# The causal mask of the diagonal scores: a product on TensorE in place of selects on GpSimd

### What does this kernel compute?

```python
def attention(x):                       # x: 8 x 512 x 128, layer norm before
    q = rope((x @ wq).reshape(8, 512, 16, 8)); k = rope((x @ wk).reshape(8, 512, 4, 8))
    v = (x @ wv).reshape(8, 512, 4, 8)  # 4 key heads, each used by 4 query heads
    scores = einsum('bshd,bthd->bhst', q, k) / sqrt(8)
    scores = where(tril, scores, -inf)
    return einsum('bhst,bthd->bshd', softmax(scores), v).reshape(8, 512, 128) @ wo

def moe(x):                             # layer norm before
    top 4 of x @ router_w + router_b, softmax over them
    gate, up = clipped x @ gate_up_proj[e] + gate_up_bias[e]
    return sum_e score_e * (((up + 1) * gate * sigmoid(1.702 * gate)) @ down_proj[e] + down_bias[e])

x = x + attention(layernorm(x)); x = x + moe(layernorm(x))
```

### What does the change do?

The eight selects on GpSimd go. A table `mask_t` (128 x 512, bf16, -1e30 where the key is later than the query, otherwise 0) is made once on GpSimd. Each diagonal unit starts with the product of `ident_bf` with the table, into the same bank, and the score product is accumulated onto it. The products with the values wait for the exponentials instead of the selects.

```diff
 POOL_ORDER
-pw.B pw.A sel.0.0 sel.0.1 sel.1.0 sel.1.1 pad sel.2.0 sel.2.1 rs.0 sel.3.0 rs.1 sel.3.1 x2l.0 x2l.1 rs.2 x2l.2 rs.3 MN.0 MN.1
+pw.B pw.A late pad rs.0 rs.1 x2l.0 x2l.1 rs.2 x2l.2 rs.3 MN.0 MN.1 MN.2 MN.3 MN.4 MN.5 MN.6 MN.7 MN.8 MN.9 MN.10 MN.11 MN.12
...
+        mask_t = sb("mask_t", [P, NG, P], BF16)
...
+            pool.first(g.memset(mask_t[:].bitcast(F32), 0.0)).then_inc(pads, 1)
...
-            def select(t, kk):
-
-                pool.wait_ge(exp_done, UNITS.index((2 * t + kk, TILES[t], 1)) + 1)
-                diag = probs[:, slot(t, TILES[t]), kk].rearrange("p h (g q) -> p (h g) q", q=P)
-                pool.first(g.affine_select(out=diag, in_=diag, compare_op=ALU.is_ge, fill=0.0, base=0,
-                                pattern=[[0, 2 * NG], [1, P]], channel_multiplier=-1)).then_inc(causal, 1)
+            def late_keys():
+
+                pool.wait_ge(pads, 3)
+                pool.first(g.affine_select(out=mask_t[:], in_=mask_t[:], compare_op=ALU.is_ge, fill=NEG, base=0,
+                                pattern=[[0, NG], [1, P]], channel_multiplier=-1)).then_inc(causal, 1)
...
-                pe.first(mm(ps_s[:, s % SCORE_BANKS, :], Ks[:, half, kk, cols(j)], Qs[:, kk, :, cols(i)], start=True, stop=True)).then_inc(sc_mm, 1)
+                if j == i:
+                    pe.wait_ge(causal, 1)
+                    pe.first(mm(ps_s[:, s % SCORE_BANKS, :], ident_bf[:], mask_t[:], start=True, stop=False))
+                pe.first(mm(ps_s[:, s % SCORE_BANKS, :], Ks[:, half, kk, cols(j)], Qs[:, kk, :, cols(i)], start=(j != i), stop=True)).then_inc(sc_mm, 1)
...
-                if j == i:
-                    pe.wait_ge(causal, 2 * (t + 1))
-                else:
-                    pe.wait_ge(exp_done, UNITS.index((2 * t + 1, j, 1)) + 1)
+                pe.wait_ge(exp_done, UNITS.index((2 * t + 1, j, 1)) + 1)
```

More of the change, by code:

```diff
@@ L96 @@
 POOL_ORDER = """
-pw.B pw.A sel.0.0 sel.0.1 sel.1.0 sel.1.1 pad sel.2.0 sel.2.1 rs.0 sel.3.0 rs.1 sel.3.1 x2l.0 x2l.1 rs.2 x2l.2 rs.3 MN.0 MN.1
-MN.2 MN.3 MN.4 MN.5 MN.6 MN.7 MN.8 MN.9 MN.10 MN.11 MN.12 MN.13 MN.14 MN.15
+pw.B pw.A late pad rs.0 rs.1 x2l.0 x2l.1 rs.2 x2l.2 rs.3 MN.0 MN.1 MN.2 MN.3 MN.4 MN.5 MN.6 MN.7 MN.8 MN.9 MN.10 MN.11 MN.12
+MN.13 MN.14 MN.15
 """.split()
@@ L392, in clip @@
                 pool.first(g.tensor_scalar(low[:, e % RING], low[:, e % RING], 2 * LIMIT, None, ALU.min)).then_inc(clip_done, 1)
-            stages = {"pw": first_deviation, "pad": pad_logits, "sel": select, "rs": deviation, "x2l": low_inputs, "MN": clip}
+            stages = {"pw": first_deviation, "pad": pad_logits, "late": late_keys, "rs": deviation, "x2l": low_inputs, "MN": clip}
             for job in POOL_ORDER:
@@ L954, in logits @@
                 if t == 0:
-                    dve.wait_ge(pads, 4)
+                    dve.wait_ge(pads, 5)
                 dve.alone()
```

### What does the profiler show before the change?

One profiled execution on the slowest core, in us unless ns is written; L12 is line 12 of the kernel. 1 busy time (PEld: TensorE's weight loads), 2 busy tenths in 40 slices (PEclk: granted clock), 3 DMA queues, 4 the chain that ended last, 5 costly groups with the idle time before them and its releaser, 6 DMA issues.

```text
span 114.0 us, 2207 instructions; the slowest of 8 cores (112.4 to 114.0 us)
## 1 busy us (share of the span) xinstructions
PE 101.4 (89%) x744; PEld 60.9 (53%) x748; DVE 94.2 (83%) x272; ACT 85.5 (75%) x165; POOL 43.7 (38%) x50
## 2 busy tenths in 40 slices
PE   4979479989899999999799969999999999999830
PEld 1357256747443445524245346744676776876630
DVE  0466886999999999999875678999898999699780
ACT  4012582699699999998589289999999997999600
POOL 6820000000031212403245722089838782994900
PEclk9999976999999999999999999999999999999995
DMA  1899998500000000000000000000000000000003
GB/s 47 138 250 332 307 336 243 222 3 3 0 6 0 0 0 0 6 0 0 0 0 0 0 0 6 3 0 0 0 6 0 0 0 0 3 3 0 6 0 92
DMA packets 2603, 5.74 MB, mean 50 GB/s; under 512 B 656, under 2 KB 2080, under 8 KB 2336
## 3 DMA queue, kind: packets, MB, share of 16 engines
q1 hardware_dynamic: 2592, 5.60, 16.9%
HBM read 5.33 MB, written 0.26 MB: 49 GB/s over the span
## 4 chain that ended last, share of the span: by engine, by line
DVE 42%; PE 33%; ACT 8%; issue 5%; DMA 3%; POOL 2%; POOLq 2%; DVEq 0%; SPq 0%; ACTq 0%
DVE negmax L910 19%; PE ps_s L592 9%; DVE gu_lo L902 5%; DVE Qs L917 4%; DMA X<-x 3%; PE ps_o L534 3%; PE ps_m L644 3%; ACT glu L761 3%; ACT low L771 3%; PE ps_x L644 3%; PE ps_o L600 2%; POOLq L215 2%; PE ps_o L644 2%; DVE acts L997 2%; POOL low L392 1%
## 5 line engine op out<-in xcount | busy, mean ns | idle before, releaser
L392 POOL TENSOR_SCALAR low<-low 128x512 f32<-128x512 f32 x16 | 25.7, 1604 | 11.6 <-ACT low L771 10.8
L377 POOL TENSOR_SCALAR_AFFINE_SELECT probs<-probs 128x1024 f32<-128x1024 f32 x8 | 9.3, 1161 | 44.8 <-ACT probs L725 44.8
L725 ACT ACTIVATE probs<-ps_s 128x512 f32<-128x512 f32 x40 | 21.5, 608 | 0.9 <-PE ps_s L520 0.6
L592 PE MATMUL ps_s<-x2hl,gu_hi 128*128 128x512 f16 (+2 forms) x72 | 19.4, 355 | 0.0
L910 DVE TENSOR_REDUCE negmax<-ps_m 128x1 f32<-128x512 f32 (+3 forms) x30 | 18.2, 634 | 1.0 <-PE ps_m L493 0.9
L520 PE MATMUL ps_s<-Qs,Ks 128*128 128x512 bf16 x40 | 13.8, 382 | 0.4 <-ACT Qs L698 0.3
L771 ACT ACTIVATE low<-ps_s,up_b,w_neg 128x512 f32<-128x512 f32 (+2 forms) x18 | 13.0, 733 | 0.7 <-DVE acts L997 0.2
L761 ACT ACTIVATE glu<-ps_s,gate_b,w_neg 128x512 f32<-128x512 f32 (+2 forms) x18 | 12.7, 732 | 1.0 <-DVE acts L997 0.8
L997 DVE SCALAR_TENSOR_TENSOR acts<-low,glu 128x512 f32<-128x512 f32 x16 | 11.2, 713 | 2.3 <-POOL low L392 1.5
L592 PE MATMUL ps_s<-x2hl,gu_lo 128*128 128x512 f16 (+2 forms) x36 | 12.6, 355 | 0.0
L776 ACT ACTIVATE glu<-glu,limit 128x512 f32<-128x512 f32 x16 | 11.3, 729 | 0.1
(11 more groups left out here) (170 smaller groups left out, 191.5 us busy)
## 6 DMA issues: line engine op xcount, KB each, us to landing
gu_s<-gate_up SPq DMA_DIRECT2D x1, 2048.0 KB, 15.1
dn_s<-down SPq DMA_DIRECT2D x1, 1024.0 KB, 15.5
selq_s<-sel_q SPq DMA_DIRECT2D x1, 768.0 KB, 9.3
con<-consts SPq DMA_DIRECT2D x1, 640.5 KB, 6.7
X<-x SPq DMA_DIRECT2D x2, 128.0 KB, 3.2
out<-y_out SPq DMA_DIRECT2D x4, 64.0 KB, 1.6
selk_s<-sel_k SPq DMA_DIRECT2D x1, 192.0 KB, 7.1
w_s<-w_qkv SPq DMA_DIRECT2D x1, 176.0 KB, 4.3
```

Of the source, the lines that this page charges most:

```text
L392: pool.first(g.tensor_scalar(low[:, e % RING], low[:, e % RING], 2 * LIMIT, None, ALU.min)).then_inc(clip_done, 1)
L592: last = pe.first(mm(bank[:, at], w[:, e, which, :], x2hl[:, xp, at], start=(k == 0), stop=(k == 2)))
L725: act.first(a.activation(probs[:, slot(t, j), kk, half, :], ps_s[:, s % SCORE_BANKS, :], ACT.Exp)).then_inc(exp_done, 1)
```

### What were the times without the change?

| | |
|---|---|
| median of the runs | 115.22 us |
| the profiled execution, its time | 115.9 us |
| its span (slowest core, 4) | 114.0 us |
| PE, DVE, ACT, POOL busy | 89%, 83%, 75%, 38% |
| chain of waits by engine | DVE 42%, PE 33%, ACT 8% |
| largest line of the chain | DVE negmax L910, 19% |
| GpSimd's selects L377 | 8, 9.3 us busy, mean 1161 ns |
| exponentials L725 | 40, 21.5 us busy, mean 608 ns |
| score products L520 | 40, 13.8 us busy, mean 382 ns |
| PE, DVE, ACT busy in 38 to 48 us | 9.95, 9.67, 9.83 us of 10 |
| PE, DVE, ACT busy in 54 to 60 us | 5.17, 4.95, 4.45 us of 6 |
| a 128x128 normalization L950 at 59.85 us | 0.35 us |

### Did it help?

Run time went up by 0.9%.

The kernel got slower: 116.31 us (median of 5 runs, 116.21 to 116.72) against 115.39 us for the kernel before in the same comparison (5 runs, 115.16 to 115.64). The ratio is 1.009, with a 95% interval of 1.0061 to 1.0119, so 0.7 to 1.4 us. Times are medians of the fast executions: one of the kernel before (123.39 us) and one of the kernel with neither selects nor mask products (121.59 us), in which the cores of one die showed a lower granted clock, are left out.

What follows compares the result with a forecast made beforehand. VectorE was taken to set most of the attention stage, PE about 55 to 62 us. Terms -1.6 + 0.85 + 0.4 = -0.35 us against 115.22 gave 114.9 us, 8 times in 10 between 113.7 and 116.3.

Steps and rivals of the forecast that it cites:

- The selects hold VectorE up, and 1.6 us come back: VectorE's weight cut (0.33 us), bias operation (0.90) and normalization (0.35 counted) run shorter without GpSimd's selects: 1.6 us back.
- Twelve products come where VectorE sets the pace, and 0.4 us leak through: Twelve of sixteen mask products, 0.21 us of PE's queue each, mostly hide behind VectorE; 0.4 us reaches the chain.
- The last four cost 0.85 us: Query tile 0's four mask products stand in PE's own stretch and cost 4 x 0.21 = 0.85 us.
- The terms add up: Over the attention stage, gain and costs simply sum: -1.6 + 0.85 + 0.4 = -0.35 us.
- The strongest way to the other side: PE, over 95% busy 38-48 us, lacks room; 2.5 of 3.4 us paid: 116.1 us; slower by over 0.5%: 0.29.

### Why was the prediction wrong?

The kernel became 0.9 us slower (115.39 to 116.31, ratio 1.009, 1.0061 to 1.0119), where 114.9 us and a gain of 0.35 were forecast. **The main cause is PE queue time: the sixteen mask products of 512 columns cost 2.57 us of the way through the attention, read from the trace between two fixed operations of VectorE (41.01 us with them, 38.44 with neither products nor selects).** Against it stand the 1.43 us that the selects' removal is worth by itself (39.87 before, 38.44 with neither), which leaves +1.14 us.

- *The selects hold VectorE up, and 1.6 us come back.* Right in kind, a little large in size. The cut of the weights went from 1.08 to 0.75 us, the 16-column bias operation from 1.06 to 0.17, the normalization from 0.93 to 0.34. With selects and products both left out the kernel took 114.13 us (ratio 0.9885, 0.9834 to 0.9936), and the trace shows 1.43 us: 0.33 at the cut and 0.90 at the bias operation, as forecast, and 0.22 around the normalization, where 0.35 was counted. In the kernel before, the bias operation ended at 54.50, right behind the select at 54.47. The Trainium skill, "SBUF — State Buffer", section "Who interferes with whom", says that VectorE in one of its two-port modes contends with GpSimd for a shared pair of ports, and that whichever issues first holds it for its whole instruction while the other fully blocks. The trace agrees, with these two ends 0.03 us apart; in which mode the bias operation ran, it doesn't show.
- *Twelve products come where VectorE sets the pace, and 0.4 us leak through.* This is the step that failed. With those twelve alone the trace shows 1.90 us above the kernel with neither (40.34 against 38.44), and the kernel took 115.66 us (ratio 1.0008, 0.9986 to 1.0031). VectorE had the largest share of the chain on the slowest core, but PE was 9.95 us busy of 10 between 38 and 48 us. At 39.5 us it had the scores for VectorE's next maximum ready only 0.07 us ahead, a third of what one mask product takes (lines below). I took the owner of the chain as the sole limit and priced PE's room at 2.2 of 2.6 us; with the twelve alone it was 2.6 - 1.90 = 0.7. The premise was weak by itself: in the same trace six of the eight cores have PE first on the chain (45% to 51%, VectorE 27% to 30%), and with neither selects nor mask products the slowest core has PE 59% and VectorE 15%. A run in which each mask product had 128 columns shows how much there was: sixteen such products cost 0.18 us, for some 0.9 us of the queue (0.05 to 0.07 us each), so some 0.7 us of PE's time were free. The other 384 columns take about 0.16 us more of the queue for each, 2.6 us in all, and cost 41.01 - 38.62 = 2.39 us.
- *The last four cost 0.85 us.* With these alone it was 0.68 us (39.12 against 38.44). The mechanism, PE's own stretch, was right, and the term a little large.
- *The terms add up.* The products' two parts do (0.68 + 1.90 = 2.58 against 2.57). The gain and the cost don't: putting the selects back beside the products cost only 0.39 us (41.40 against 41.01; the kernel took 117.08 us, ratio 1.0129, 1.0092 to 1.0167), not 1.43. Before, PE stood idle for 0.78 us waiting for VectorE's first finished heads. After the change, the heads were ready at 55.41 and PE reached them at 56.02 without a pause. Starting from the products the change is +1.53 (41.40 - 39.87) and then -0.39; starting from the selects it is -1.43 and then +2.57. Both are +1.14.
- *The strongest way to the other side* (PE has no room, 2.5 of 3.4 us reach the chain, 116.1 us) is nearly what happened: 2.57 us did, of 3.5. It was named and given too little weight, and the measured 116.31 us lies just above the upper bound.

PE's lead at 39.5 us, in the kernel before: the scores for a row maximum were complete at 39.06 + 0.38 = 39.44 by PE's record, and VectorE began to read them at 39.51.

```profile
39.06 0.38 PE L493 MATMUL ps_s<-Ks,Qs 128*128 128x256 bf16 x2
39.27 0.38 PE L520 MATMUL ps_s<-Qs,Ks 128*128 128x512 bf16 x1
```

```profile
39.51 0.68 DVE L910 TENSOR_REDUCE negmax<-ps_s 128x2 f32<-128x512 f32 x1
```

What it isn't: with the mask product moved ahead of the wait for the turned maxima, the trace is 0.22 us shorter (40.79 against 41.01; ratio to before 1.0055, 1.0020 to 1.0091, against 1.0090), so a longer way behind that wait explains one product's worth at most. And with 128 columns the number of products, weight loads and waits was that of the change, at a cost of 0.18 us. Nor is it that each mask product holds one of the three score banks longer: the idle times that the profile lists for PE from 28 to 70 us after the change are 0.61 us for ScalarE's first copy into `Qs` and 0.48, 0.25 and 0.19 us for later copies, none for an exponential, which is what frees a bank. By an estimate from the starts of its products PE waits for a free bank nowhere more than 0.04 us.

On the price of a product: a mask product takes 0.21 us of the queue at a granted clock of 1.00, the level of 2.4 GHz. The Trainium skill, "TensorE: Matmul & The Clock Gate", section "Back-to-back issue gap", gives 518 cycles for 512 columns in isolation, an estimate of 0.216 us at 2.4 GHz, which this trace bears out; its 131 ns for a sustained stream is not what the spacing here shows.

### What carries over to other kernels?

An operation that nobody waits for can still cost time through what it holds up on another engine; compare twins of the same form under it and beside it before calling it free. Here PE was not the first on the chain that was read, but it was 9.95 of 10 us busy, and of 3.5 us of work moved to it 2.57 were paid; so count the queue time that is free, and not the chain's shares, and read the chain on more than one core before naming the engine that sets the pace. And a gain and a cost that meet at the same wait are not summed: whichever engine is later there pays, so a hold-up of one engine is worth less once the other is late.

### What did the runs show of the hardware?

The hold-up works in both directions. The select that began at 53.05 us in the kernel before, while VectorE's cut of the weights ran from 52.77 to 53.52, took 1.42 us instead of the usual 1.09. The excess is 0.33 us, and the cut ran on for 0.47 us after the select's start. Another select, begun at 56.58 us under the cut of 56.18 to 56.92, took 1.30 us.

Not every operation of VectorE is held up. The select of 42.42 to 43.51 us lay over a reduction of scores from PSUM (0.68 us) and the copy of turned maxima from PSUM (0.70 us); both take as long without selects, 0.68 and 0.70 us after the change.

The cost of a small extra product was lower than expected: with 128 columns and a weight load of its own it moved the next product by only 0.05 us, although the load's record is 0.10 us long and the product's 0.22 us.
